# First stage of a two-layer megakernel: who reverses the rows of x, and the order of taps, turns, base weights and Hankel pieces

### What does this kernel compute?

```python
def get_kernel(log_dt, C, log_A_real, A_imag, length):        # per channel h of 32, 64 states n
    Cc = C[..., 0] + 1j * C[..., 1]
    dt = exp(log_dt); A = -exp(log_A_real) + 1j * A_imag
    dtA = A * dt[:, None]
    P = dtA[:, :, None] * arange(length)
    Cs = Cc * (exp(dtA) - 1.0) / A
    return 2.0 * einsum('hn,hnl->hl', Cs, exp(P)).real        # taps, 32 x 512

def L0_cond(u, length, ...):                                 # u = x, 32 x 32 x 512 (batch, channel, time)
    mask = arange(512) < length[:, None]
    u_m = u * mask[:, None, :]
    y = irfft(rfft(u_m, 1024) * rfft(kernel, 1024))[..., :512]  # causal convolution per channel
    return (y + u_m * D[:, None]) * mask[:, None, :]

def L0_ffn(x, base_w, base_b, A, B, router_w):               # 16 experts of rank 64, best 2 of softmax
    base_out = x @ base_w.T + base_b
    delta = einsum('bse,bsr,eor->bso', combine(softmax(x @ router_w.T)), x @ A.T, B)
    return base_out + delta * 0.5

x = x + L0_ffn(L0_cond(x, ...))
x = x + L1_ffn(L1_cond(x, ...))    # L1_cond: paged attention, 32 query and 8 key heads; L1_ffn: 8 low-rank experts, best 2
```

### What does the change do?

ScalarE reverses the rows of x instead of GpSimd, four turned rows of x and four reversed rows in alternation. TensorE turns the first four reversed rows ahead of the taps and the other four between the two halves of taps; turned x and reversed rows have four banks each instead of two. ScalarE copies three of the four base weight blocks ahead of the sines, and takes two passes over 128x768 (square, and 1 - 2s) that VectorE did. The first 2 MB Hankel piece is split into two of 1 MB, and the second half of the taps is written to HBM behind the issue of the first of them. The key loads wait for the last Hankel piece instead of the second.

```diff
--- before.py
+++ after.py
@@ -171,7 +171,7 @@
         sin_arg, sin_ok = sem("sin_arg"), sem("sin_ok")
         taps_in, taps_ps, taps_cp, taps_sb, pad_out, taps_out = (sem(n) for n in (
             "taps_in", "taps_ps", "taps_cp", "taps_sb", "pad_out", "taps_out"))
-        hank_in = [sem(f"hank_in{i}") for i in range(4)]
+        hank_in = [sem(f"hank_in{i}") for i in range(5)]
         xrev_ok = sem("xrev_ok")
         xf_done, xt_done, xf_cp, xr_cp = sem("xf_done"), sem("xt_done"), sem("xf_cp"), sem("xr_cp")
         conv_done, conv_cp = sem("conv_done"), sem("conv_cp")
@@ -261,6 +261,14 @@
         A_Z1, A_RH, A_SM = 0, 44 * KB, 48 * KB
         A_ZT = 36 * KB
 
+        HANKEL = ((0, 4), (4, 4), (8, 8), (16, 8), (24, 8))
+
+        def reversed_bank(t):
+            return (2, 3, 4, 7)[t % 4]
+
+        def turned_x_bank(t):
+            return (5, 6, 0, 1)[t % 4]
+
         def token_weights(m):
             return wide(A_ if m >= 8 else M_, (A_Z1 if m >= 8 else M_U) + (m % 8) * 512)
 
@@ -340,7 +348,7 @@
                 for e in range(8):
                     sp.dma_start(v(M_, (M_FB + i) * SLOT + e * R0, [512, 4], [1, R0]),
                                  dap(ffnB, (8 * i + e) * HID * R0, [[R0, P], [P * R0, 4], [1, R0]])).then_inc(slot_in[i], 16)
-            sp.wait_ge(hank_in[1], 16)
+            sp.wait_ge(hank_in[4], 16)
 
 
             def key_load(i, half):
@@ -550,30 +558,32 @@
                 pts(maskr[:, j * B:(j + 1) * B], lenf[:, :], cst[:, C_FR + j:C_FR + j + 1], ALU.is_gt, 1.0, ALU.mult).then_inc(mask_ok, 1)
 
 
-            pool.wait_ge(x_in, 16)
-            for t in range(NT):
-                nc.gpsimd.tensor_copy(v(M_, M_Y + t * HID, [P, NJ], [1, P]),
-                                      v(A_, A_X + t * HID + P - 1, [P, NJ], [-1, P])).then_inc(xrev_ok, 1)
-
-
             zeros = idxv[0:S, 0:P - 1].bitcast(F32)
             nc.gpsimd.memset(zeros, 0.0).then_inc(zero_ok, 1)
             pool.wait_ge(zero_ok, 1)
             pool.dma_start(dap(kpad, 0, [[KPAD, S], [1, P - 1]]), zeros).then_inc(pad_out, 16)
-            for half in range(2):
+            def pad_rows(half):
                 pool.wait_ge(taps_sb, half + 1)
                 pool.dma_start(dap(kpad, half * (S // 2) * KPAD + P - 1, [[KR, KQ], [KPAD, S // 2], [1, KR]]),
                                v(A_, A_KQ + half * 512, [KR, S // 2], [1, KR], rows=KQ)).then_inc(taps_out, 16)
-                pool.wait_ge(taps_out, 16 * half + 16)
-                if half == 0:
-                    pool.wait_ge(pad_out, 16)
-                for g in (0, 1) if half == 0 else (2, 3):
-                    if g == 1:
-                        pool.wait_ge(taps_ps, 2)
-                    if g == 2:
-                        pool.wait_ge(xt_done, NT)
-                    pool.dma_start(v(A_, g * 8 * 512, [512, 8], [1, 512]),
-                                   dap(kpad, g * 8 * KPAD, [[1, P], [KPAD, 8], [1, 512]])).then_inc(hank_in[g], 16)
+
+            def hankel(g):
+                first, n = HANKEL[g]
+                pool.dma_start(v(A_, first * 512, [512, n], [1, 512]),
+                               dap(kpad, first * KPAD, [[1, P], [KPAD, n], [1, 512]])).then_inc(hank_in[g], 16)
+
+            pad_rows(0)
+            pool.wait_ge(taps_out, 16)
+            pool.wait_ge(pad_out, 16)
+            hankel(0)
+            pad_rows(1)
+            hankel(1)
+            pool.wait_ge(taps_ps, 2)
+            hankel(2)
+            pool.wait_ge(taps_out, 32)
+            pool.wait_ge(xt_done, NT)
+            hankel(3)
+            hankel(4)
 
 
             pool.wait_ge(conv_done, 8)
@@ -685,20 +695,21 @@
 
 
             def turn_x(t):
-                q = t % 2
-                if t >= 2:
-                    pe.wait_ge(xf_cp, t - 1)
+                if t == 2:
+                    pe.wait_ge(tp_act, 4)
+                    pe.wait_ge(tp_dve, 4)
+                if t >= 4:
+                    pe.wait_ge(xf_cp, t - 3)
                 for j in range(NJ):
-                    last = tp(bank(q, P, j * P), v(A_, A_X + t * HID + j * P, [1, P]))
+                    last = tp(bank(turned_x_bank(t), P, j * P), v(A_, A_X + t * HID + j * P, [1, P]))
                 last.then_inc(xf_done, 1)
 
             def turn_reversed(t):
-                q = t % 2
                 pe.wait_ge(xrev_ok, t + 1)
-                if t >= 2:
-                    pe.wait_ge(xr_cp, t - 1)
+                if t >= 4:
+                    pe.wait_ge(xr_cp, t - 3)
                 for j in range(NJ):
-                    last = tp(bank(2 + q, P, j * P), v(M_, M_Y + t * HID + j * P, [1, P]))
+                    last = tp(bank(reversed_bank(t), P, j * P), v(M_, M_Y + t * HID + j * P, [1, P]))
                 last.then_inc(xt_done, 1)
 
             def taps(g):
@@ -709,18 +720,18 @@
                                   v(A_, A_EM + c * 768 + hh * NX, [1, KR], p0=64 * g, rows=64), c == 0, c == 1)
                 last.then_inc(taps_ps, 1)
 
-            pe.wait_ge(tp_act, 4)
-            pe.wait_ge(tp_dve, 4)
             pe.wait_ge(x_in, 16)
+            pe.wait_ge(exp_arg, 1)
             for t in range(NT):
                 turn_x(t)
-            pe.wait_ge(taps_in, 1)
-            taps(0)
             for t in range(NT // 2):
                 turn_reversed(t)
-            taps(1)
+            pe.wait_ge(taps_in, 1)
+            pe.wait_ge(xf_cp, 5)
+            taps(0)
             for t in range(NT // 2, NT):
                 turn_reversed(t)
+            taps(1)
 
 
             pe.wait_ge(xf_cp, NT)
@@ -742,8 +753,9 @@
                 g, q = h // 4, h % 4
                 if q == 0 and g >= 4:
                     pe.wait_ge(conv_cp, g - 3)
-                if h % 8 == 0:
-                    pe.wait_ge(hank_in[h // 8], 16)
+                for i in range(5):
+                    if h == HANKEL[i][0]:
+                        pe.wait_ge(hank_in[i], 16)
                 for d in range(NJ):
                     last = mm(bank(4 + g % 4, (NJ - d) * B, q * P + d * B),
                               v(A_, h * 512 + d * P, [1, P]),
@@ -1188,15 +1200,33 @@
             act.wait_ge(exp_arg, 1)
             nc.scalar.activation(v(A_, A_BIG + 4 * 768, [1, 768]), v(A_, A_BIG + 4 * 768, [1, 768]), ACT.Exp).then_inc(exp_ok, 1)
             all_jobs(0, lambda j: (dst_small(j), bank(j, 152)))
+
+            def base_job(j):
+                act.wait_ge(tp_done, 4 + j + 1)
+                copy(wide(M_, M_BW + j * 512), bank(j)).then_inc((tp_act, tp_dve)[j % 2], 1)
+
+            for j in range(3):
+                base_job(j)
             act.wait_ge(sin_arg, 1)
             nc.scalar.activation(v(A_, A_BIG + 768, [1, 768]), v(A_, A_BIG + 3 * 768, [1, 768]), ACT.Sin).then_inc(sin_ok, 1)
             nc.scalar.activation(v(A_, A_BIG + 2 * 768, [1, 768]), v(A_, A_BIG + 3 * 768, [1, 768]), ACT.Sin, scale=0.5).then_inc(sin_ok, 1)
-            all_jobs(1, lambda j: (wide(M_, M_BW + j * 512), bank(j)))
-
-
-            for t in range(NT):
-                act.wait_ge(xf_done, t + 1)
-                copy(v(x1T, t * P, [TOK, NJ], [1, P]), v(PS, (t % 2) * 512, [P, NJ], [1, P])).then_inc(xf_cp, 1)
+            act.wait_ge(sin_ok, 2)
+            nc.scalar.activation(v(A_, A_BIG, [1, 768]), v(A_, A_BIG + 2 * 768, [1, 768]), ACT.Square).then_inc(sin_ok, 1)
+            act.wait_ge(sin_ok, 3)
+            nc.scalar.activation(v(A_, A_BIG + 2 * 768, [1, 768]), v(A_, A_BIG, [1, 768]), ACT.Copy, bias=1.0, scale=-2.0).then_inc(sin_ok, 1)
+            base_job(3)
+
+            def reverse_rows(t):
+                copy(v(M_, M_Y + t * HID, [P, NJ], [1, P]),
+                     v(A_, A_X + t * HID + P - 1, [P, NJ], [-1, P])).then_inc(xrev_ok, 1)
+
+            act.wait_ge(x_in, 16)
+            for half in range(2):
+                for t in range(half * 4, half * 4 + 4):
+                    act.wait_ge(xf_done, t + 1)
+                    copy(v(x1T, t * P, [TOK, NJ], [1, P]), v(PS, turned_x_bank(t) * 512, [P, NJ], [1, P])).then_inc(xf_cp, 1)
+                for t in range(half * 4, half * 4 + 4):
+                    reverse_rows(t)
             for half in range(2):
                 act.wait_ge(taps_ps, half + 1)
                 copy(v(A_, A_KQ + half * 512, [1, 512], rows=KQ), v(PS, (5 + half) * 512, [1, 512], rows=KQ)).then_inc(taps_cp, 1)
@@ -1604,11 +1634,10 @@
             link(tt(tmp(17), tmp(16), hi16(16), ALU.add))
             link(ve.reciprocal(tmp(17), tmp(17)))
 
-            dve.wait_ge(sin_ok, 2)
+            dve.wait_ge(sin_ok, 4)
             s1 = v(A_, A_BIG + 768 + 1, [NX, 16])
-            h1 = v(A_, A_BIG + 2 * 768 + 1, [NX, 16])
-            link(tt(tmp(10), h1, h1, ALU.mult))
-            link(tt(tmp(10), tmp(10), tmp(9), ALU.mult))
+            h1 = v(A_, A_BIG + 1, [NX, 16])
+            link(tt(tmp(10), h1, tmp(9), ALU.mult))
             link(stt(tmp(10), tmp(10), -2.0, tmp(8), ALU.mult, ALU.add))
             link(tt(tmp(11), s1, tmp(9), ALU.mult))
 
```

(24 more changed lines are left out.)

### What did one profiled run look like?

One profiled execution on the slowest core, in us unless ns is written; L12 is line 12 of the kernel. 1 busy time (PEld: TensorE's weight loads), 2 busy tenths in 40 slices (PEclk: granted clock), 3 DMA queues, 4 the chain that ended last, 5 costly groups with the idle time before them and its releaser, 6 DMA issues.

```text
span 1376.5 us, 31161 instructions
## 1 busy us (share of the span) xinstructions
PE 1343.6 (98%) x8789; PEld 1206.5 (88%) x8789; DVE 941.7 (68%) x2781; ACT 953.4 (69%) x2768; POOL 600.7 (44%) x680
## 2 busy tenths in 40 slices
PE   4999999999999999999999999999999999999999
PEld 3876788888888888999999999999999998888876
DVE  6426667767776816888888888888888884333344
ACT  3112369999999936899898998998899984322321
POOL 3100003333333378777777777777777720000000
PEclk9899999999999999999999999999999999999999
DMA  6716985555555387888988888888889883344201
GB/s 192 275 45 185 251 261 166 195 169 183 168 192 174 108 251 268 304 273 301 304 298 287 275 287 293 307 282 287 273 299 307 288 270 120 113 151 150 86 1 61
DMA packets 233384, 299.34 MB, mean 217 GB/s; under 512 B 29194, under 2 KB 168010, under 8 KB 233330
## 3 DMA queue, kind: packets, MB, share of 16 engines
q1 hardware_dynamic: 202130, 193.93, 43.5%
q0 software_dynamic: 31200, 104.73, 22.7%
HBM read 236.59 MB, written 62.01 MB: 217 GB/s over the span
## 4 chain that ended last, share of the span: by engine, by line
PE 62%; issue 26%; POOL 7%; DVE 3%; DMA 1%; ACT 0%; POOLq 0%; SPq 0%; ACTq 0%; DVEq 0%
PE PS L659 52%; PE PS L656 9%; POOL x1T L589 4%; POOL A_ L611 2%; DVE A_ L1540 1%; DVE A_ L1543 1%; DMA M_<-in_L_cond_v_cache,idc 1%; DVE R_ L1543 1%; ACT R_ L1172 0%; DVE A_ L1546 0%; DMA A_<-in_L_cond_log_dt 0%; POOL M_ L633 0%; POOL A_ L622 0%; DVE M_ L1543 0%; DVE M_ L1546 0%
## 5 line engine op out<-in xcount | busy, mean ns | idle before, releaser
L659 PE MATMUL PS<-R_ 128*128 128x512 f32 (+2 forms) x3112 | 767.8, 390 | 2.2 <-DVE R_ L1543 1.8
L659 PEld LDWEIGHTS PS<-R_ 128*128 128x128 f32 (+1 forms) x3112 | 555.2, 188 | 94.0 <-issue 5.2
L1172 ACT ACTIVATE M_<-PS 128x512 f32<-128x512 f32 (+1 forms) x487 | 269.6, 555 | 135.5 <-PE PS L656 64.8
L1543 DVE TENSOR_TENSOR R_<-A_,R_ 128x416 fp32r<-128x416 f32 (+1 forms) x344 | 229.0, 667 | 163.1 <-ACT R_ L1172 160.8
L1172 ACT ACTIVATE R_<-A_ 128x416 fp32r<-128x416 f32 (+1 forms) x344 | 202.4, 598 | 152.8 <-PE PS L659 144.8
L656 PE MATMUL PS<-cst,M_ 128*128 128x128 f32 x1632 | 254.9, 278 | 9.1 <-DMA M_<-in_L_ffn_gate_w 2.4
L611 POOL DMA_INDIRECT A_<-scratch_kT,idc x212 | 222.9, 1051 | 59.8 <-issue 55.2
L589 POOL TENSOR_TENSOR x1T<-x1T 128x512 f32<-128x512 f32 x80 | 102.9, 1287 | 290.3 <-DVE x1T L1543 290.2
L656 PEld LDWEIGHTS PS<-cst,M_ 128*128 128x128 f32 x1632 | 195.4, 143 | 19.5 <-issue 7.7
L659 PE MATMUL PS<-M_,A_ 128*128 128x128 f32 (+3 forms) x1536 | 198.9, 275 | 0.0
L659 PE MATMUL PS<-M_ 128*128 128x128 f32 (+1 forms) x1344 | 197.1, 290 | 1.6 <-DMA M_<-in_L_cond_v_cache,idc 1.1
(11 more groups left out here) (107 smaller groups left out, 1069.3 us busy)
## 6 DMA issues: line engine op xcount, KB each, us to landing
A_<-scratch_kT SPq DMA_DIRECT2D x300, 128.0 KB
scratch_qT<-M_ SPq DMA_DIRECT2D x32, 512.0 KB, 3.0
M_<-scratch_qT SPq DMA_DIRECT2D x32, 512.0 KB
scratch_oT<-M_ SPq DMA_DIRECT2D x30, 512.0 KB
A_<-scratch_oT SPq DMA_DIRECT2D x8, 1920.0 KB, 10.5
A_<-scratch_kpad POOLq DMA_DIRECT2D x4, 2048.0 KB, 11.7
M_<-in_L_cond_k_cache SPq DMA_DIRECT2D x8, 1024.0 KB, 11.4
scratch_kT<-A_ SPq DMA_DIRECT2D x8, 1024.0 KB, 9.7
```

Source lines behind the costliest of these rows:

```text
L659: return nc.tensor.matmul(o, l, r, start=start, stop=stop)
L1172: return nc.scalar.activation(o, i, ACT.Copy)
L1543: return ve.tensor_tensor(o, a, b, op)
```

### How fast was the old version?

| what | before |
|---|---|
| time, median of 3 runs | 1381.33 us (1380.18 to 1384.85) |
| time of the profiled execution | 1378.34 us |
| its span | 1376.5 us |
| busy PE (TensorE) | 1343.6 us, 98% |
| busy DVE (VectorE) / ACT (ScalarE) / POOL (GpSimd) | 941.7 / 953.4 / 600.7 us |
| DMA | 299.34 MB, mean 217 GB/s |

### What was predicted before the run?

VectorE's tap chain, then TensorE, was taken to bound the kernel up to its end. Gains of 1.7, 4.2 and about 1.2 us made 7.1, less 0.4 for small waits: 6.7 us net, 1374.6 us, range 1369.5 to 1379.0.

### Did it help?

The edit saved 0.6% of the run time.

| what | before | after |
|---|---|---|
| median of 6 executions each, same comparison | 1381.49 us (1379.61 to 1384.85) | 1369.9 us (1368.55 to 1387.02) |
| the same, a second comparison on another chip | 1378.7 us (29 executions, 1375.7 to 1380.75) | 1372.32 us (10 executions, 1367.18 to 1380.3) |
| profiled execution, its span | 1378.34 us, 1376.5 us | 1387.02 us, 1385.2 us |
| its mean granted clock | 0.992 | 0.989 |
| busy DVE / ACT / POOL | 941.7 / 953.4 / 600.7 us | 943.4 / 959.8 / 590.3 us |

The ratio of the times is 0.994 with an interval of 0.9914 to 0.9966, and 0.9951 (0.993 to 0.9973) in the second comparison: a gain of 0.5 to 0.6 per cent. By the medians it is 11.6 us in the first comparison, of which the ratio of 0.994 shows only about 8, and 6.4 us in the second.

A forecast was written before the change was run, and what follows sets the result against it.

The forecast's parts named there:

- Three links off VectorE's chain, the first taps 1.7 us earlier: VectorE's chain for the taps: three links removed, first taps start near 30.9 instead of 32.60, 1.7 us gained.
- ScalarE's two added passes end ahead of the moment when VectorE asks: ScalarE before the taps: two added 128x768 passes, 0.83 us each, end ahead of 24.2, when VectorE asks for them.
- Four turns ahead of the taps, 4.2 us, and 1.2 us of pauses: TensorE around the taps: four reversed-row turns move into idle time, 4.2 us; four banks remove about 1.2 us of pauses.
- The first Hankel piece leaves 2 us earlier, the last lands near 63: Hankel transfers: halved first piece leaves about 2 us earlier than 39.85; last lands near 63, before head 24 needs it.
- 0.4 us for all small waits: Deduction of 0.4 us from the gain for small waits, leaving 6.7 us net.
- The clock, left open in the forecast: TensorE's granted clock before the convolution: if 0.50 lasts to 49 as before, expert weight turns lengthen and half the gain goes.
- if it rises early, 10 us are won: TensorE's clock before the convolution: if it rises early from 0.50, the gain is 10 us.
- The forecast's way to a slower kernel: Convolution: TensorE waits for Hankel pieces, half runs at 0.50, 17.6 us more against 6.7, about 1392 us; slower given 0.06.

The follow-up runs named there:

- second profile: Profiled execution of the changed kernel run once more with nothing altered; that run took 1372.32 us, ratio 0.9951 to the kernel before.

### Why was the prediction right, and what it did not see?

The forecast was 1374.6 us, a gain of 6.7 us, from a convolution (the stage that TensorE bounds) that starts earlier. The changed kernel took 1369.9 us against 1381.5 us in the comparison that followed, and 1372.3 against 1378.7 us on another chip. Direction and mechanism hold. That the size holds too is partly luck: the convolution starts 9.6 to 11.1 us earlier and not 6.7, and a low clock in the convolution, in some of the executions, and a longer attention stage, in some, took part of it back.

**The main cause.** The convolution starts at 42.5 to 44.1 us instead of 53.6 us, and TensorE is busy nearly all the time from there to the end (99 per cent from 42 us on in the profile named next), so that an earlier start reaches the end as long as the clock stays. In a profiled execution whose convolution ran at 1.00 (the changed kernel with 14 idle transposes ahead of it) it started 11.3 us earlier than before, its last group began 10.9 us earlier, and the span was 9.9 us shorter, 1366.6 against 1376.5 us (on another chip). Of the 11.1 us in the first profile of the changed kernel 3.5 come from taps that start earlier, 3.1 from taps at full clock, 6.4 from shorter stretches between the taps and behind them, and 1.9 are lost again ahead of the convolution. How much of the start an execution keeps depends first on the clock in the convolution. In the slowest one TensorE was busy at 0.50 from 44 to 66 us, and at 85 us it stood where it had stood before the change. Nine of sixteen executions had a mean clock of 0.997 or more and took 1368.9 us in the mean; seven had 0.994 or less and took 1377.6 us.

**"Three links off VectorE's chain, the first taps 1.7 us earlier": right, and too small.** They came 2.2 and 3.5 us earlier, at 30.45 and 29.06 instead of 32.60. Counted from the chain's first small operation (128x16), they came after 11.7 and 11.3 instead of 14.8 us. With the reversals given back to GpSimd, and the three links still gone, they came after 13.1 us: that is the 1.7 us of the forecast. Not seen were the other 1.4 to 1.8 us, by which GpSimd's reversals held up VectorE. During GpSimd's eight copies six small operations took 3.27 us in all, with the copies gone from GpSimd 1.22 us; with the copies given back to GpSimd alone they took 2.95 us. The Trainium skill, "SBUF — State Buffer", section "Who interferes with whom", says that a VectorE instruction with two SBUF inputs contends with a GpSimd instruction that reads SBUF, and calls the port pair that they share an exclusive lock; by that rule, the trace agrees: VectorE's operations with two such inputs, of 0.2 us alone, took about the 0.56 us of one GpSimd copy. An operation with one SBUF input and a scalar took 0.53 instead of 0.17 us beside them as well. In the time of the kernel this cannot be seen: with the reversals given back to GpSimd it took 1373.05 us, against 1372.32 us of the changed kernel.

**"ScalarE's two added passes end ahead of the moment when VectorE asks": wrong by 1.1 us.** They ended at 21.98, ahead of the forecast's 24.2, but VectorE, no longer held up, asked at 21.0 and waited 1.07 us (1.21 in the second profile). A side that becomes faster moves the moment at which its partner is late.

**"Four turns ahead of the taps, 4.2 us, and 1.2 us of pauses": right in kind, 6.4 us for 5.4.** From the end of the first taps to the start of the second it was 4.1 us before and 2.3 after, from the end of the second taps to the turns of expert weights 5.4 before and 0.9 after. The full clock in that stretch has a part in it. With TensorE's and VectorE's order alone put back, the convolution started at 46.7, 2.6 to 4.2 us later than in the changed kernel. That kernel took 1375.2 us against 1381.1 us of before beside it, a gain of 5.9 us next to the changed kernel's 6.4 us on the second chip: its profiled convolution ran at 1.00, behind no wait for a transfer. So the order's share is shown in the start and not in the time.

**"The first Hankel piece leaves 2 us earlier, the last lands near 63": the issue was 4.4 us earlier, the last piece landed by 59.9, when the key loads behind it went out.** Missed was that the first piece now sets the start of the convolution. TensorE was ready at 40.8 and waited 1.7 us for it, 2.2 in the second profile. The forecast booked 0.4 us for all small waits. With the Hankel side as before (pieces of 2 MB, the second half of the taps written behind the second piece, the key loads sent earlier) the wait was 3.8 us and the kernel took 1380.7 us, no less than the 1378.7 us of before beside it. So the new Hankel side is what lets the rest of the change count. The three parts of it were not told apart. The key loads are an unlikely cause: TensorE had no wait within the convolution in that profile, and lost only 0.5 us on the one of before from the last group of the convolution to the end.

**The clock, left open in the forecast, did both things.** It was at 1.00 from 25.8 to 42.9 us, over the taps, which took 2.04 instead of 3.59 us each, 3.1 us in all; before the change it had been at 0.50 from 30.9 to 48.0 us, ahead of the convolution, after TensorE's wait of 5.3 us. The forecast's "if it rises early, 10 us are won" came true where the clock then stayed: the executions at 0.997 and more took 10.7 us less than before on the second chip (1368.0 against 1378.7 us). In the others it fell in the convolution, where every lost microsecond counts, 0.4 and 1.4 us behind its start in the two profiles. What TensorE did before it fell, in the first of them: taps (64x16 weights), a pause of 0.9 us, turns with pauses of 0.2 us, and the wait of 1.7 us. Whether the wait lets the clock fall is open. For it speaks the time at 0.50 anywhere in an execution: with the wait filled 7 us in the mean of six executions, with 1.7 to 2.2 us of wait 16 us in the mean of ten, with 3.8 us 32 us in the mean of eight. Against it speak the first six executions of the changed kernel, with the same wait unfilled, which had 9.7 us in the mean and 5.5 us without the slowest, and the single profiles, where waits of 1.5, 1.7, 2.2 and 3.8 us were followed by 13.7, 23.9, 13.7 and 17.1 us at 0.50. The values of ten and of eight come from one chip, the one with the filled wait from another. The Trainium skill, "TensorE: Matmul & The Clock Gate", "Part 1: The HAM clock gate (the "warmup" mystery)", says of the matmuls at the low clock at a kernel's start that their number differs from run to run of the same kernel; the spread of 0.988 to 0.999 between executions of one program is of that kind, though in the profiles most of it lies in the convolution, not at the start. It also says that activity releases the throttle; the 22 us from 44 to 66, busy throughout and at 0.50, do not fit that as it stands, and the measurement decides. The forecast's way to a slower kernel, half of the convolution at 0.50 behind a wait for a Hankel piece, is seen in the slowest execution (1387.0 us): 23.9 us at 0.50 cost 11.3 us there, and 8.5 us more were lost behind the convolution. It did not happen in the median.

**Still open.** Keeping TensorE busy in the kernel before did not lower its median (1378.9 against 1378.7 us): the added transposes ended 2.3 us before the taps and the clock fell all the same. Its one execution at a clock of 1.000 took 1372.5 us. Against the 1368.0 us of the changed kernel at 0.997 and more on the same chip that would leave 4.5 us for the order of the work, and make the rest of the gain low clock that the kernel before always had and the changed kernel often avoids; it rests on one execution. The attention stage, which the change does not touch, was longer in all seven other profiles than in the one of before: by 5.0 us in both profiles of the changed kernel, by 0.2 to 3.6 us with something put back or filled. In the three with the longest (3.6 to 5.0 us) VectorE was busy 904 to 906 us behind the convolution, in the five other profiles, before included, 897 to 900 us. What sets this was not pursued, nor whether the change has a part in it; it is not small beside a gain of 6.4 to 11.6 us.

### What carries over to other kernels?

When a stage that is not bound by TensorE is shortened, look at what TensorE does just ahead of the stage that is bound by it, and at the clock inside that stage. The 23.9 us at 0.50 of the worst execution cost 11.3 us there, all that the earlier start had won; before the change 17.1 us at 0.50 stood ahead of that stage, where they made the taps 3.1 us longer. A wait of two microseconds ahead of the stage is a possible, not a proven, reason for the fall. If the start of that stage depends on a transfer, make its first piece small, issue it first, and try filling what is left of the wait. Time such a kernel more than a few times and put each time beside its mean granted clock: the sixteen executions here spread over 20 us. Look also at neighbours of a chain of small VectorE operations: GpSimd copies beside it can more than double each of them.

### What did the runs show of the hardware that was not expected?

- TensorE was busy without a break from 42.5 to 66 us and its clock stayed at 0.50 for nearly all of it, while with 14 idle transposes ahead of them the same matmuls ran at 1.00: 64 of them took 13.52 or 7.36 us.
- The clock fell after a wait of only 1.7 us that came behind small matmuls and short pauses, and in another profile after one of 1.5 us.
- Single 128x16 operations of VectorE took 0.53 instead of 0.17 us beside GpSimd copies of 128x512, and a reversed copy of 128x512 cost ScalarE 0.55 us, no more than GpSimd's 0.56.
